# Two of eight dequantisation pieces moved from VectorE to GpSimd in a decoder's opening stage

## The chip, the cores and the metric

The kernel runs on one core of a Trainium2 chip. The metric is the device time of one execution in microseconds (us). PE is TensorE (matmuls; PEld its weight loads), DVE is VectorE, ACT is ScalarE, POOL is GpSimd, SP is SyncE, which here only issues DMAs. SBUF is the on-chip working memory, PSUM the memory that matmuls write.

## The reference

A decoder of four layers on x of 8 sequences of 128 tokens with 256 features. Each layer adds a self-attention, a cross-attention (or what stands for it) and a feed-forward part, each behind a layer norm. What matters here is the feed-forward part of the second layer, whose weights come packed, two 4-bit codes to an integer, with a scale for each block of 32:

```python
NVFP4_LUT = [0, .5, 1, 1.5, 2, 3, 4, 6, -0, -.5, -1, -1.5, -2, -3, -4, -6]
def dequant_nvfp4(W_packed, scales, block=32):
    low = W_packed & 15
    high = W_packed >> 4 & 15
    idx = jnp.stack([low, high], axis=-1).reshape(N, -1)
    vals = NVFP4_LUT[idx]
    vals = vals.reshape(N, K // block, block) * scales[:, :, None]
...
out = (gelu(x @ Wg.T) * (x @ Wu.T)) @ Wd.T      # Wg, Wu, Wd dequantised, 2048 x 256 each
```

## The kernel before

The program has two parts with a barrier of all engines (`clear()`) between them. The first part prepares data once. The second is a loop of two turns, each over four sequences, in which all layers run; it reads the dequantised weights (`f_weights` in the trace, `f1` in the code) through the ring buffer, and nothing in it starts before the barrier.

In the first part DVE works through one list: the ternary weights of the first attention (L569 to L592), the rounding of two weight matrices (L596), the keys of a cross-attention (L599 to L605), some small tables (L608 to L626), a split of the keys into bf16 parts for eight blocks (`split_k`, L320 to L340), the rounding of the values (L633 to L641), and then the decoding of the packed weights. PE's matmuls and ACT's copies run beside this list and feed it; DVE waits for them by semaphores.

The packed weights are cut into eight pieces of 128 partitions by 768 integers, with 768 scales each. `decode` turns a piece into two chunks of 768 values. It is written once for both engines, with two different beginnings: DVE takes the codes apart with shifts on 16-bit integers, POOL with float arithmetic (multiply, round by adding and subtracting a large constant, compare); from L400 on the two do the same. Constants at the head of the file say how many pieces each engine takes: POOL the first `POOL_PIECES`, DVE the other `DVE_PIECES`. Before the change POOL takes none, and has nothing else to do in the first part but one memset.

Each engine has its own two input buffers, outputs and intermediates (`pool_mem` in the ring, `O`, `acts` and `tmp`; `dve_mem` in the arena's tail, `scratch` and `QTX`). SP loads the first two pieces of `pool_mem` at the head of its queue, whatever the constants are, and the first two of `dve_mem` when the weights of L596 are ready (`p_w3q`). ACT stores DVE's pieces to `f1` and loads the next ones; SP does the same for POOL's:

```python
for i in range(POOL_PIECES):
    sp.wait_ge(S("g_out"), i + 1)
    store_piece(sp, pool_mem, i, i, S(f"g_st{i % 2}"))
    if i + 2 < POOL_PIECES:
        load_piece(sp, pool_mem, i + 2, i + 2, S(f"g_ld{i % 2}"))
```

DVE's pieces come last in its list, so the barrier follows the last of them, a few memsets (L653 to L656) and the store of the last piece. In `decode` D and N (Q and R on POOL) record an instruction; D and Q also wait for it to end, on the same engine.

Of the kernel before, what the change touches and what calls it, by code (L numbers as in the profile page):

```python
# [39 lines left out]

F1_CHUNKS, F2_CHUNKS, F3_CHUNKS = 16, 6, 17
CH = 3 * EC * P
POOL_PIECES, DVE_PIECES = 0, 8
RING = 3


# [1872 lines left out]
```

How the kernel before makes its waits and increments, by code:

```python
        def step(eng, ins, name):  # L296
            counts[name] = counts.get(name, 0) + 1
            ins.then_inc(S(name), 1)
            eng.wait_ge(S(name), counts[name])
# [118 lines left out]
        def pool_pieces(pool, n):  # L419
            def Q(ins, name="g_pool"):
                step(pool, ins, name)
            def R(ins, name="g_pool"):
                signal(ins, name)
            for i in range(n):
                pool.wait_ge(S(f"g_ld{i % 2}"), 32 * (i // 2 + 1))
                if i >= 2:
                    pool.wait_ge(S(f"g_st{i % 2}"), 32 * (i // 2))
                Q(decode(pool, Q, R, pool_mem, i), "g_out")
# [16 lines left out]
            @block.sync  # L447
            def _(sp):
                sp.dma_start(keep[:], ap["pk_keep"]).then_inc(S("p_ldk"), 16)
                sp.dma_start(const[:], ap["pk_const"]).then_inc(S("p_ld"), 16)
                sp.dma_start(arena[:, 0:width(PACKS["pro"])], ap["pk_pro"]).then_inc(S("p_ldw"), 16)
                for i in range(2):
                    load_piece(sp, pool_mem, i, i, S(f"g_ld{i}"))
                sp.wait_ge(S("p_w3q"), 1)
                for i in range(2):
                    load_piece(sp, dve_mem, i, POOL_PIECES + i, S(f"f_ld{i}"))
                for i in range(POOL_PIECES):
                    sp.wait_ge(S("g_out"), i + 1)
                    store_piece(sp, pool_mem, i, i, S(f"g_st{i % 2}"))
                    if i + 2 < POOL_PIECES:
                        load_piece(sp, pool_mem, i + 2, i + 2, S(f"g_ld{i % 2}"))
```

## Time and profile before

| | |
|---|---|
| median of 3 runs | 2167.67 us (2166.19 to 2169.19) |
| the profiled execution: its time | 2167.67 us |
| the profiled execution: its span, first to last instruction | 2165.7 us |
| mean granted clock of TensorE | 0.864 of full speed |
| busy: PE, PEld, DVE, ACT, POOL | 1626.7, 953.8, 1397.0, 737.1, 201.9 us |
| decoding of the eight pieces on DVE | 88.66 to 156.16 us |
| first load behind the barrier issued | 160.88 us |

A time is that of a whole execution; the span is what the trace covers. "Busy" sums the time in which an engine runs an instruction that counts. Times inside the trace count from the first instruction. In a row of the trace L320 is line 320 of the kernel. Many lines are those of a helper, so that one line stands for work in several places.

### The profile page before, as it was taken

What the parts mean: (1) busy time and instruction counts of PE and PEld (TensorE: products, weight loads), DVE (VectorE), ACT (ScalarE), POOL (GpSimd) and SP (SyncE); (2) the same over time, 40 slices, a digit from 0 to 9 for tenths busy, and PEclk for the clock granted to TensorE, in tenths of its full rate; (3) what the DMA queues carried; (4) which work ended last, traced back from release to release, by engine and by line L of the source; (5) the groups of instructions that cost most, each with busy time, mean ns of one, the idle gap of its engine ahead of it and who ended that gap; (6) DMA issues with size and microseconds to landing.
All of it is one profiled execution on the core that took longest, in us unless ns stands there. A gap on an engine that the chain in (4) does not pass through costs nothing. (4 is left out here: it accounts for less than half of the span.)

```text
span 2165.7 us, 27050 instructions
## 1 busy us (share of the span) xinstructions
PE 1626.7 (75%) x9994; PEld 953.8 (44%) x10018; DVE 1397.0 (65%) x3148; ACT 737.1 (34%) x1187; POOL 201.9 (9%) x327
## 2 busy tenths in 40 slices
PE   5306686699897777667795777589998777775888
PEld 3204454222455545455453554322255544553644
DVE  6997555788446747677444674688745765676643
ACT  1302331599423203233210331189822401331310
POOL 0001200000002302112000120000000230121100
PEclk9557788699999998888897888789999989987999
DMA  3142001000020110000022000000012002000012
GB/s 142 43 162 81 1 2 37 0 1 1 18 80 23 59 44 20 33 1 2 15 73 107 1 1 15 22 1 1 1 54 66 18 41 64 28 6 0 1 48 64
DMA packets 23924, 74.59 MB, mean 34 GB/s; under 512 B 2288, under 2 KB 6768, under 8 KB 21744
## 3 DMA queue, kind: packets, MB, share of 16 engines
q1 hardware_dynamic: 18576, 59.72, 8.3%
q10 hardware_dynamic: 5216, 13.11, 1.7%
q8 instruction: 82, 1.34, 0.3%
q14 instruction: 50, 0.41, 0.1%
HBM read 65.48 MB, written 7.34 MB: 34 GB/s over the span
## 5 line engine op out<-in xcount | busy, mean ns | idle before, releaser
L938 PE MATMUL PS<-acts,ring 128*128 128x512 f32 (+1 forms) x624 | 286.9, 605 | 4.7 <-ACT acts L1189 2.7
L780 PE MATMUL PS<-const,acts 128*128 128x128 f32 x256 | 59.2, 395 | 230.6 <-DMA acts<-in_ctx 86.9
L1189 ACT COPY acts<-PS 128x512 f32<-128x512 f32 x84 | 49.2, 586 | 478.5 <-PE PS L780 478.2
L1268 ACT ACTIVATE scratch<-PS,log 128x512 int16<-128x512 f32 x256 | 197.2, 964 | 4.5 <-PE PS L1043 2.7
L1677 DVE TENSOR_REDUCE XNM<-PS 128x1 f32<-128x1024 f32 x128 | 156.6, 1223 | 40.6 <-PE PS L1029 39.2
L1260 ACT ACTIVATE scratch<-PS,XNM 128x1024 bf16<-128x1024 f32 x128 | 176.8, 1382 | 10.0 <-DVE XNM L1677 9.7
L938 PEld LDWEIGHTS PS<-acts,ring 128*128 128x128 f32 (+1 forms) x624 | 118.7, 192 | 131.4 <-issue 121.3
L804 PE MATMUL PS<-arena,acts 128*128 128x256 f32 (+2 forms) x512 | 172.7, 497 | 2.5 <-DVE tmp L1864 2.1
L1336 POOL TENSOR_TENSOR rstd<-rstd,half_neg 128x4 f32<-128x4 f32 x30 | 30.2, 1008 | 1508.4 <-DVE rstd L1423 1377.0
L1204 ACT COPY QTX<-PS 96x1024 bf16<-96x1024 bf16 x96 | 92.1, 1009 | 213.2 <-PE PS L825 213.2
L847 PE MATMUL PS<-QTX 96*128 96x128 bf16 x1536 | 150.5, 231 | 11.4 <-DVE QTX L1485 11.4
L780 PEld LDWEIGHTS PS<-const,acts 128*128 128x128 f32 x256 | 43.9, 202 | 246.3 <-issue 140.0
L847 PEld LDWEIGHTS PS<-QTX 96*128 96x128 bf16 x1536 | 118.0, 104 | 57.7 <-issue 31.3
L1492 DVE TENSOR_REDUCE NM<-PS 128x4 f32<-128x512 f32 x192 | 122.9, 686 | 21.3 <-PE PS L847 18.9
L804 PEld LDWEIGHTS PS<-arena,acts 128*128 128x128 f32 x512 | 108.4, 223 | 60.6 <-issue 43.1
L1225 ACT ACTIVATE scratch<-PS 128x512 f32<-128x512 f32 x192 | 99.1, 602 | 96.0 <-PE PS L879 96.0
L1754 DVE SCALAR_TENSOR_TENSOR tmp<-tmp,PS 128x512 f32<-128x512 f32 (+1 forms) x46 | 31.6, 687 | 152.0 <-ACT tmp L1293 102.7
L843 PE MATMUL PS<-constb 128*128 128x512 bf16 x256 | 106.6, 417 | 29.5 <-DVE QTX L1485 29.5
L825 PE MATMUL PS<-constb,QS 128*96 128x128 bf16 x768 | 65.8, 253 | 55.8 <-DVE QS L324 44.1
L1042 PE MATMUL PS<-QTX,KTX 96*128 96x512 bf16 x256 | 100.6, 393 | 6.8 <-ACT scratch L1268 4.4
L1029 PE MATMUL PS<-KTX,QTX 96*128 96x512 bf16 x256 | 84.0, 414 | 12.8 <-ACT scratch L1260 8.9
L1043 PE MATMUL PS<-XMT,constb 128*128 128x512 bf16 x234 | 89.7, 384 | 0.0
(332 smaller groups left out, 2891.3 us busy)
## 6 DMA issues: line engine op xcount, KB each, us to landing
ring<-in_f SPq DMA_DIRECT2D x46, 384.0 KB, 3.0
ring<-f_weights SPq DMA_DIRECT2D x32, 384.0 KB, 3.1
f_weights<-scratch ACTq DMA_DIRECT2D x16, 384.0 KB, 2.8
QTX<-in_toeplitz SPq DMA_DIRECT2D x2, 2048.0 KB, 8.0
arena<-in_pk_l3f SPq DMA_DIRECT2D x2, 1673.0 KB, 6.7
arena<-in_f_codes ACTq DMA_DIRECT2D x6, 384.0 KB, 4.2
arena<-in_pk_l2a SPq DMA_DIRECT2D x2, 1152.0 KB, 5.1
arena<-in_pk_l0f SPq DMA_DIRECT2D x2, 1056.0 KB, 7.8
```

Of the source, the lines that this page charges most:

```text
L780: mm = pe.transpose(PS[:, g // 2, at:at + P], src(g, c), ident)
L804: mm = pe.matmul(o, src[:, c, g * P:(g + 1) * P], w[:, c, n0:n1], start=c == 0, stop=c == w.shape[1] - 1)
L843: pe.matmul(PS[:, 4 + c], identb, spread(partb(name), 1, 4), start=True, stop=False, skip_group_check=True)
L847: mm = pe.matmul(PS[:, 4 + c, j * P:(j + 1) * P], a, b, start=j == 0 and not CAUSAL[k], stop=True, skip_group_check=True)
L938: mm = pe.matmul(PS[0:m, F_UP[i % 2][u]], w[:, u * E + c * P:u * E + c * P + m], src[:, c], start=c == 0, stop=c == EC - 1)
L1042: pe.matmul(o, KTX[0:PR, h, kb * P:(kb + 1) * P], QTX[0:PR, h], start=True, stop=False)
L1204: A(act.copy(QT[0:PR, g % 2, 8 * s:8 * s + 8].rearrange("p h t -> p (h t)"), psb(s)[0:PR, :]), "a_qT")
L1225: A(act.activation(PT[:, c * 512:(c + 1) * 512], PS[:, 4 + c], ACT.Exp), "a_exp")
L1260: A(act.activation(JUNK[:, i % 2], PS[:, ROWS[i % 2]:ROWS[i % 2] + 2].rearrange("p b f -> p (b f)"), ACT.Exp, bias=XNM[:, h % 2, g:g + 1], ...
L1268: A(act.activation(EX[:, i % 2, m], PS[:, 4 + m], ACT.Exp, bias=log255[:]), "x_eb")
L1492: (D if c == 3 else N)(dve.tensor_reduce(NM[:, 0, 4 * c:4 * c + 4], PS[:, 4 + c].rearrange("p (j t) -> p j t", j=4), AX.X, ALU.max, negate ...
L1677: D(dve.tensor_reduce(XNM[:, h % 2, g:g + 1], PS[:, ROWS[i % 2]:ROWS[i % 2] + 2] .rearrange("p b f -> p (b f)"), AX.X, ALU.max, negate=Tru ...
```

## The change

Two constants. POOL decodes pieces 0 and 1, DVE the pieces 2 to 7.

```diff
 F1_CHUNKS, F2_CHUNKS, F3_CHUNKS = 16, 6, 17
 CH = 3 * EC * P
-POOL_PIECES, DVE_PIECES = 0, 8
+POOL_PIECES, DVE_PIECES = 2, 6
 RING = 3
```

This is what POOL runs for a piece and DVE doesn't (768 words a partition; `n`, `mag`, `factor`, `val` and `over` hold 1536 values):

```python
D(e.tensor_scalar(c, mem["codes"][i % 2].bitcast(I32), 1.0, 0.0, ALU.mult, ALU.add))
D(e.tensor_scalar(rest, c, 1.0 / 16.0, -15.0 / 32.0, ALU.mult, ALU.add))
D(e.tensor_scalar(words(n, 1), rest, MAGIC, MAGIC, ALU.add, ALU.subtract))
D(e.tensor_scalar(rest, words(n, 1), -16.0, None, ALU.mult))
D(e.tensor_tensor(words(n, 0), rest, c, ALU.add))
D(e.tensor_scalar(factor, n, 8.0, -8.0, ALU.is_ge, ALU.mult))
D(e.tensor_tensor(mag, n, factor, ALU.add))
N(e.tensor_scalar(factor, factor, 0.125, 0.5, ALU.mult, ALU.add))
```

Behind it come, on either engine, two `tensor_scalar` and three `tensor_tensor` of 1536 elements, and six `tensor_tensor` of 256 that multiply by the scales.

## Rows read from the trace of the kernel before

**Rows 1.** The page: busy us with share and instructions; ended-last chain by engine.
```profile
PE 1626.7 (75%) x9994; PEld 953.8 (44%) x10018; DVE 1397.0 (65%) x3148; ACT 737.1 (34%) x1187; POOL 201.9 (9%) x327
...
PE 26%; DVE 11%; ACT 5%; issue 3%; DMA 1%; POOL 1%; DVEq 0%; SPq 0%; ACTq 0%; POOLq 0%
```

**Rows 2.** Stretches: us, busy PE, PEld, DVE, ACT, POOL, clock, DMA share, GB/s.
```profile
49.40:88.66 39.26, 14.27 (x134) 12.71 (x134) 35.73 (x89) 15.35 (x10) 0.00 (x0) 0.65 0.00 1
88.66:156.16 67.50, 4.68 (x32) 2.83 (x32) 65.59 (x136) 4.69 (x8) 0.00 (x0) 0.50 0.43 152
```

**Rows 3.** Order of time, the decode on DVE: start, us, engine, line, operation.
```profile
88.66 0.56 DVE L393 CAST scratch<-arena 128x768 int16<-128x768 int32 x1
...
155.74 0.42 DVE L414 TENSOR_TENSOR scratch<-QTX,acts 128x256 f32<-128x256 bf16 x1
...
160.88 0.41 SPq L719 DMA_DIRECT2D acts<-in_x  x1
```

**Rows 4.** Order of time, DVE from 22 to 51 us; in brackets idle before, releaser.
```profile
22.54 1.22 DVE L344 TENSOR_REDUCE small<-arena 128x4 f32<-128x1024 f32 x1
...
26.93 1.23 DVE L596 TENSOR_TENSOR arena<-arena,small 128x1024 f32<-128x1024 f32 x1
...
34.81 2.29 DVE L599 TENSOR_TENSOR scratch<-PS,arena 128x2048 f32<-128x2048 f32 x1 [6.66 <-PE PS L484]
...
37.14 2.29 DVE L344 TENSOR_REDUCE small<-scratch 128x128 f32<-128x2048 f32 x1
...
49.42 0.69 DVE L608 COPY w<-PS 128x512 f32<-128x512 f32 x1 [1.57 <-PE PS L500]
```

**Rows 5.** DMA issues from 0 to 20 us: count, size, us to landing.
```profile
ring<-in_f_scales SPq DMA_DIRECT2D x1, 384.0 KB, 12.6
```

**Rows 6.** Order of time, POOL's instructions that DVE didn't hold up.
```profile
197.25 0.31 POOL L321 TENSOR_TENSOR res<-scratch,KS 128x64 f32<-128x64 f32 x1
...
259.00 0.62 POOL L339 COPY KS<-KS 128x512 bf16<-128x512 bf16 x1
...
260.15 0.40 POOL L320 CAST KS<-acts 128x256 bf16<-128x256 f32 x1
260.63 0.67 POOL L321 TENSOR_TENSOR res<-acts,KS 128x256 f32<-128x256 f32 x1
...
736.36 1.07 POOL L1371 TENSOR_TENSOR scratch<-acts 128x512 f32<-128x512 f32 x1 [3.84 <-PE PS L1114]
```

**Rows 7.** Order of time, DVE alone (187, 199 us) and with POOL beside it.
```profile
187.06 0.43 DVE L322 CAST QS<-res 128x512 bf16<-128x512 f32 x1
...
199.57 0.18 DVE L321 TENSOR_TENSOR NM<-NM,NMS 128x16 f32<-128x16 f32 x1
...
256.10 0.50 DVE L321 TENSOR_TENSOR res<-acts,QS 128x256 f32<-128x256 f32 x1
256.41 0.72 POOL L321 TENSOR_TENSOR res<-acts,KS 128x256 f32<-128x256 f32 x1
256.63 0.78 DVE L322 CAST QS<-res 128x512 bf16<-128x512 f32 x1
...
686.66 2.48 DVE L1492 TENSOR_REDUCE NM<-PS 128x4 f32<-128x512 f32 x4 [0.94 <-PE PS L847]
...
689.41 0.62 POOL L339 COPY KS<-KS 128x512 bf16<-128x512 bf16 x1
689.41 0.63 DVE L321 TENSOR_TENSOR NM<-NM,NMS 128x16 f32<-128x16 f32 x1
```

**Rows 8.** Order of time, DVE's first split cast, and its longest reduce.
```profile
54.53 0.29 DVE L320 CAST KS<-scratch 128x256 bf16<-128x256 f32 x1
...
74.47 4.42 DVE L633 TENSOR_REDUCE small<-QTX 128x4 f32<-128x4096 f32 x1
```

**Rows 9.** Order of time, DVE and POOL on small tiles beside each other.
```profile
192.73 0.43 DVE L321 TENSOR_TENSOR res<-scratch,QS 128x256 f32<-128x256 f32 x1
192.87 0.45 POOL L321 TENSOR_TENSOR res<-scratch,KS 128x64 f32<-128x64 f32 x1
```

## The prediction

> **What bounds the kernel now.** I read the page first: the share of each engine and the chain that ended last [rows 1]. They say that the whole kernel is mostly TensorE and that POOL is nearly idle, which would make POOL look like free room. But the change touches only the stage ahead of the barrier, so the second view is the table of busy time by stretch for that stage [rows 2]. The reader is to see there that from 88.66 to 156.16 us DVE is busy 65.59 of 67.50 us while PE is busy 4.68 and POOL 0.00. In this stretch DVE alone sets the end. The third view is the order in time [rows 3]. The first decoded piece begins at 88.66 and the last instruction of the eighth ends at 155.74 + 0.42 = 156.16, so a piece takes 67.50 / 8 = 8.44 us; SP issues the first load behind the barrier at 160.88. The loads of the pieces are never waited for: DVE has 1.91 us without work in 67.50, split over 136 instructions. Ahead of that, the trace in order of time shows two waits of DVE that matter: 6.66 us for PE L484 ahead of L599, and 1.57 us for PE L500 ahead of L608 [rows 4]; from 49.40 to 88.66 DVE is busy 35.73 of 39.26 us, in 89 instructions with a short gap each [rows 2]. So everything that DVE does from 34.81 to 156.16, except for that 1.57, moves the barrier one for one, and everything behind the barrier moves with it.
>
> **What it removes.** Two of DVE's eight pieces: 2 x 8.44 = **16.9 us** off DVE's path [rows 2, 3]. The four loads of the two POOL buffers at the head of SP's queue are made before too, unused (they are not behind the constant), so they add no traffic; on ACT's queue two load pairs and two stores of DVE's pieces go, and the two stores come back on SP's queue. SP has nothing else to do between its loads for DVE and the barrier, so its new waits on `g_out` hold up nobody. ACT's last store follows DVE's last piece as before. These queue changes I cost at nothing: the DMA share is 0.00 from 49.40 to 88.66 and 0.43 in the decode [rows 2], and the cover is DVE's work up to its last piece.
>
> **What it adds: POOL's two pieces.** On POOL a piece is 19 instructions: 8 `tensor_scalar` (4 of 768 elements, 4 of 1536: 9216 elements) and 11 `tensor_tensor` (768, 4 of 1536, 6 of 256: 8448). POOL can start once piece 0 has landed; SP issues its loads within the first 3 us and the scales take 12.6 us to land [rows 5], so about 15.5 us. The nearest durations [rows 6], of instructions that nothing held up: COPY of 512 in 0.62 us and CAST of 256 in 0.40, so 0.86 ns an element and 0.18 us fixed; `tensor_tensor` of 64, 256 and 512 in 0.31, 0.67 and 1.07 us, so 1.56 ns (from 256 to 512) to 1.88 ns (from 64 to 256) an element. For `tensor_tensor` I take 1.70, between. `tensor_scalar` is not to be seen on POOL. It reads one tensor, which puts it nearest to COPY, but here it does two operations on each element. I take 1.10 ns, and keep 0.86 and 1.88 as its ends. A piece is then 8448 x 1.70 = 14.4 plus 9216 x 1.10 = 10.1, 24.5 us, and with 19 times 0.18 us fixed and 0.08 us between two instructions (260.15 + 0.40 to 260.63, [rows 6]) it takes 29.4 us of POOL, two of them 59 us. Started at 15.5 and with turns lost to DVE they are over near 95 us, well before DVE would end. So POOL's own time is hidden. What it does to DVE is not.
>
> **What that costs DVE.** This is the term that decides. Where the two engines work together in the trace of before, they take turns [rows 7]. POOL's `tensor_tensor` of 256 starts at 256.41, and DVE's CAST behind it, 0.43 us when alone (187.06), takes 0.78: 0.35 us lost. At 689.41 a DVE `tensor_tensor` of 16 elements, 0.18 us when alone (199.57), takes 0.63 beside a POOL COPY of 512: 0.45 lost. Against 256 x 1.56 = 0.40 and 512 x 0.86 = 0.44 us, DVE loses about POOL's time by the element, with none of the fixed part. Behind a small POOL CAST it loses less (L321 takes 0.50 us at 256.10, and 0.43 in [rows 9]), so I take off 0.1 us an instruction. A piece on POOL then costs DVE 24.5 - 1.9 = 22.6 us, two 45.2 us, as long as DVE is running instructions of the two kinds that lost time, one input and output both in SBUF, or two inputs in SBUF. Nearly all of its work from POOL's start to 88.66 is of these kinds.
>
> The Trainium skill, page "SBUF — State Buffer", section "Who interferes with whom", says that POOL and DVE share one pair of ports, held by one instruction for its whole length while the other stands still. Its kinds of DVE instruction are the ones above; on the length these rows disagree, since 0.35 lost is about half of POOL's 0.67 to 0.72 us. By that rule the sum below would end 11 us higher (it is the third rival).
>
> What is to be taken off the 45.2: POOL's time that meets DVE idle or in an instruction that isn't touched. DVE's reduces from PSUM take 2.48 us for four, 0.62 each, while POOL works beside them (686.66, [rows 7]); I take both kinds, reduces and reads of PSUM, as untouched. So the wait of 6.66 us; the reduce of 1.22 us; L599, which reads PSUM, and the reduce at 37.14, 4.58 us together less 0.35 us for each of two POOL instructions (fixed part, gap and the 0.1), 3.9; the wait of 1.57; and the two copies of L608 out of PSUM, 2 x 0.69 with a gap, less 0.35, 1.1 [rows 4]. Together 14.5 us. The wait of 6.66 can be used up because PE's L484 needs nothing of DVE's, and the weights that DVE hands over at 28.16 (L596) are first asked for by PE L500, whose end DVE waits for until 49.42. DVE loses 45.2 - 14.5 = 30.7 us, and is given 16.9.
>
> **Sum:** +30.7 - 16.9 = **+13.8 us**. Span 2165.7 + 13.8 = 2179.5; this execution took 2.0 us more than its span, so 2181.5. Its time, 2167.67, is also the median of the three runs. Behind the barrier I cost nothing: the same loads begin from the same state, with PE at the low clock of 0.50 for some 70 us before it, as before [rows 2].
>
> **Ends.** Low: 1.56 and 0.86 ns give 21.1 - 1.9 = 19.2 a piece, 38.4 - 14.5 - 16.9 = +7.0, 2174.7. High: 1.88 for both gives 33.2 - 1.9 = 31.3 a piece; POOL is then still at work at the reduce of 4.42 us (L633) [rows 8], which is free, so 62.6 - 14.5 - 4.1 - 16.9 = +27.1, 2194.8. The page "GPSIMD Engine Reference" of the Trainium skill, section "Performance versus the Vector engine", gives 4497 ns for a `tensor_tensor` of 2048 elements, 2.2 ns an element; by it the two-input part would be 18.6 in place of 14.4 us a piece and the sum 8.4 us higher. The trace stays below it: 1.07 us for 512.
>
> **Rivals.**
> 1. *Faster: POOL is the one that waits.* Beside its smallest instructions DVE keeps its time: 0.43 us at 192.73, while POOL's `tensor_tensor` of 64 stretches from 0.31 to 0.45 [rows 9]. If DVE won as a rule, POOL's pieces would be nearly free: 2167.7 - 16.9 = 2150.8. Against it stand 0.78 and 0.63 us in rows 7. It decides below 15.7 us lost a piece, (16.9 + 14.5) / 2; my low end is 19.2. Chance 0.12.
> 2. *No change.* Loss and gain cancel within 4.3 us, about 0.2%, which is what a measurement of this kernel can tell from no change. That wants 13.5 to 17.9 us a piece, so a rate below every row, or more untouched DVE work than I counted. 2167.7. Chance 0.08.
> 3. *Whole instructions are held.* DVE also loses POOL's fixed part: 24.5 + 19 x 0.18 = 28 us a piece instead of 22.6, 11 us more: 2192.5. For it speaks only that large instructions are not in the rows. Chance 0.10.
> 4. *POOL's `tensor_scalar` is slow.* With compares, and with int32 in and float out, it may cost twice `tensor_tensor`'s highest rate, 3.8 ns. Then 35.0 + 14.4 - 1.9 = 47.5 a piece, and 95.0 - 14.5 - 4.1 - 16.9 = +59.5: 2227. POOL then works into DVE's decode, but still ends before it. Chance 0.08.
>
> **How the numbers follow.** My forecast, in its own range of 2174 to 2196, has 0.62. Slower is forecast, rival 3 and rival 4: 0.80; same 0.08; faster 0.12. The range of 2171 to 2205 takes in the forecast with both ends, rival 3 and a part of what lies between them and rivals 2 and 4, and leaves out rival 1, most of rival 4 and the lower part of rival 2.
>
> **What the profile after would show.** Right: POOL busy some 60 us or more before the barrier, first at about 15.5; DVE's `tensor_copy` of its own first piece beginning near 119 us in place of 88.66; DVE's casts of L320 to L324 stretched from 0.29 us [rows 8] to 1 to 3 us where a large POOL instruction falls on them, its reduces unchanged; the six pieces at 8.44 us each; SP L719 near 174.7. Wrong, if the first DVE piece begins by 105 us (then POOL's load on DVE was smaller than the gain), if the six pieces are themselves stretched (POOL slower than I took it), or if the time behind the barrier moves by more than a microsecond.

## The result and the profile after

The changed kernel takes 2202.39 us (median of 5 runs, 2198.85 to 2203.76), the kernel before 2168.55 in runs on the same chips; the ratio is 1.0158, 95% interval 1.0146 to 1.0171. It is 34 us slower. The forecast was 13.8 us slower, 2181.5, in a range of 2171 to 2205: the sign and the range held, the size was off by a factor of two and a half. The time lies above the forecast's own range (2174 to 2196) and above its high end (2194.8); only the margin kept for the rivals takes it in.

The page of the changed kernel has POOL up from 201.9 to 294.7 us of busy time and DVE, which decodes two pieces fewer, up from 1397.0 to 1438.5 [rows 1]:

```profile
PE 1636.9 (74%) x10018; PEld 959.6 (44%) x10018; DVE 1438.5 (65%) x3114; ACT 737.8 (33%) x1187; POOL 294.7 (13%) x365
```

The table by stretch of the changed kernel, columns as in [rows 2], cut where POOL's first piece begins and ends, where its second ends, and at the two ends of DVE's decode:

```profile
15.50:67.10 51.60, 29.09 (x94) 19.07 (x94) 50.21 (x28) 8.31 (x14) 50.44 (x19) 0.88 0.14 47
67.10:110.90 43.80, 4.36 (x37) 3.96 (x38) 42.74 (x31) 3.73 (x2) 42.63 (x20) 0.50 0.05 18
110.90:137.40 26.50, 9.99 (x94) 8.83 (x92) 24.68 (x53) 11.17 (x6) 0.00 (x0) 0.56 0.08 30
137.40:188.10 50.70, 4.68 (x32) 2.83 (x32) 49.19 (x102) 4.70 (x8) 0.00 (x0) 0.50 0.40 140
```

Read DVE's instruction counts. In the second stretch DVE is "busy" 42.74 of 43.80 us and gets through 31 instructions, mostly casts and subtractions of 256 elements that take 0.29 to 0.43 us alone. Busy time here is time spent standing. The last stretch is the six pieces: 50.70 / 6 = 8.45 us each, against 8.44 before. Nothing of the loss lies in the decode itself.

The order of time of the changed kernel, DVE and POOL side by side, and the two marks that answer to [rows 3]:

```profile
26.93 5.39 POOL L389 TENSOR_SCALAR acts<-acts 128x1536 bf16<-128x1536 bf16 x1
27.12 4.97 DVE L348 TENSOR_TENSOR arena<-arena,small 128x1024 f32<-128x1024 f32 x1
...
38.80 2.29 DVE L599 TENSOR_TENSOR scratch<-PS,arena 128x2048 f32<-128x2048 f32 x1
...
76.02 5.39 POOL L389 TENSOR_SCALAR acts<-acts 128x1536 bf16<-128x1536 bf16 x1
76.05 5.51 DVE L320 CAST KS<-scratch 128x256 bf16<-128x256 f32 x1
...
137.39 0.56 DVE L393 CAST scratch<-arena 128x768 int16<-128x768 int32 x1
...
192.75 0.41 SPq L719 DMA_DIRECT2D acts<-in_x  x1
```

A cast that takes 0.29 us alone [rows 8] takes 5.51 beside one POOL instruction. L599, which reads PSUM, keeps its 2.29 us [rows 4], and the wait of 6.66 us ahead of it is gone, used up. DVE's first piece begins at 137.39 in place of 88.66, 48.7 us late, and the first load behind the barrier is issued at 192.75 in place of 160.88: 48.7 - 16.9 = 31.8. The other 2 of the 34 us lie behind the barrier.

POOL's second piece, whose instructions hardly wait, is the view that the prediction lacked:

```profile
67.21 0.83 POOL L384 TENSOR_SCALAR tmp<-ring 128x768 f32<-128x768 int32 x1
68.13 0.83 POOL L385 TENSOR_SCALAR acts<-tmp 128x768 f32<-128x768 f32 x1
69.04 2.79 POOL L386 TENSOR_SCALAR acts<-acts 128x768 bf16<-128x768 f32 x1
71.91 2.14 POOL L387 TENSOR_SCALAR acts<-acts 128x768 f32<-128x768 bf16 x1
...
84.66 1.53 POOL L391 TENSOR_SCALAR acts<-acts 128x1536 bf16<-128x1536 bf16 x1
86.27 5.38 POOL L400 TENSOR_SCALAR tmp<-acts 128x1536 bf16<-128x1536 bf16 x1
91.73 5.39 POOL L401 TENSOR_SCALAR acts<-acts 128x1536 bf16<-128x1536 bf16 x1
97.20 3.08 POOL L402 TENSOR_TENSOR acts<-acts,tmp 128x1536 bf16<-128x1536 bf16 x1
```

L391 and L400 have the same size, type and engine, and differ by a factor of 3.5. What differs is the pair of operations: multiply and add in L384, L385 and L391; add and subtract in L386, multiply alone in L387, compare and multiply in L389 and L401, subtract and maximum in L400.

### The profile page after: what moved, and what is told of

Read it like the earlier page. It is cut to its first block and busy times, and to the rows that moved or that the text cites. A ratio compares the mean times of both kernels' runs of the same rounds, so it can differ in the third digit from the quotient of the medians.

```text
span 2203.6 us, 27072 instructions
## 1 busy us (share of the span) xinstructions
PE 1636.9 (74%) x10018; PEld 959.6 (44%) x10018; DVE 1438.5 (65%) x3114; ACT 737.8 (33%) x1187; POOL 294.7 (13%) x365
## 5 line engine op out<-in xcount | busy, mean ns | idle before, releaser
L1492 DVE TENSOR_REDUCE NM<-PS 128x4 f32<-128x512 f32 x192 | 122.7, 686 | 20.5 <-PE PS L847 18.1
L1754 DVE SCALAR_TENSOR_TENSOR tmp<-tmp,PS 128x512 f32<-128x512 f32 (+1 forms) x46 | 31.6, 687 | 152.8 <-ACT tmp L1293 102.7
L1043 PE MATMUL PS<-XMT,constb 128*128 128x512 bf16 x256 | 98.5, 385 | 0.0
```

Source lines behind the costliest of these rows:

```text
L1043: pe.matmul(o, partb("onesb"), XMT[:, h % 2], start=False, stop=True)\
L1492: (D if c == 3 else N)(dve.tensor_reduce(NM[:, 0, 4 * c:4 * c + 4], PS[:, 4 + c].rearrange("p (j t) -> p j t", j=4), AX.X, ALU.max, negate ...
```

## The experiments

In what follows "the mark" is the issue of the first load behind the barrier. The kernel before had a median of 2166.29 us in the runs beside the first four experiments, 2168.39 beside the next three and 2166.59 beside the last three.

**The two halves of the change apart.** Added work alone: both constants are set to `2, 8`, DVE's pieces start at 0 again, POOL's are not stored.

```diff
-POOL_PIECES, DVE_PIECES = 2, 6
+POOL_PIECES, DVE_PIECES = 2, 8
...
-                    store_piece(sp, pool_mem, i, i, S(f"g_st{i % 2}"))
```

> DVE decodes all eight pieces again (as before), POOL decodes its two as well but stores nothing, so this is the added work alone; the result is unchanged. Theory A (POOL's work only slows DVE through what they share, and the two parts of the change add up): the first load behind the barrier goes from 160.88 to 192.75 + 16.9 = 209.6 us, the time to some 2168.5 + 48.8 + 2 = 2219 us. Theory B (part of the loss comes from the moved stores on SP's queue or from the shorter decode on DVE): clearly under 205 us for the first load.

Measured: the mark at 209.62, 2217.6 us, ratio 1.0235 (1.0218 to 1.0252). Less the 16.9 us of two pieces the mark would be 192.7, and the changed kernel's is 192.75. Neither the moved stores nor the shorter decode has a part in it.

Removed work alone, with pieces 0 and 1 left out:

```diff
-POOL_PIECES, DVE_PIECES = 0, 8
+POOL_PIECES, DVE_PIECES = 0, 6
...
-                                src = f1[i]
+                                src = f1[max(i, 4)]
```

> DVE decodes six pieces, POOL none; pieces 0 and 1 are left out, and the second feed-forward part reads chunk 4 in place of chunks 0 to 3. This is the removed work alone. Theory A: first load behind the barrier at 160.88 - 16.9 = 144.0 us, time 2151.6 us. Theory B (the six pieces run into their loads or stores once the DMA queues are re-cut): more than 145.5 us.

Measured: the mark at 142.90, 2151.04 us, ratio 0.9928 (0.9912 to 0.9945). The gain of 16.9 us was sized rightly at the mark. (It is 1.1 us earlier than 144.0, 1.0 of that because this execution begins its decode at 87.62 and not at 88.66; see "Where POOL runs".) Of the 18.0 us that the mark moves, 15.3 arrive in the time.

**One piece.** The constants are set to `1, 7`.

> POOL decodes one piece, DVE seven; computation unchanged. Theory A (the loss is as long as POOL's piece, whose tensor_scalar are slow): in the changed kernel DVE is 14.9 us late at L618 when POOL's first piece ends, so the first load behind the barrier comes at 160.88 + 14.9 - 8.4 = 167.4 us and the time is near 2175 us. With the rates of the prediction (22.6 us a piece, 14.5 free, 8.4 gained) it would be 160.6 us and no change of the time.

Measured: the mark at 167.43, 2176.9 us, ratio 1.0048 (1.0031 to 1.0064). Already one piece costs more than it gives, although it alone has the wait of 6.66 us and L599 to hide behind.

**The operations.** Every `tensor_scalar` of POOL becomes a multiply and an add, so that POOL's two pieces hold other values:

```diff
-                D(e.tensor_scalar(words(n, 1), rest, MAGIC, MAGIC, ALU.add, ALU.subtract))
-                D(e.tensor_scalar(rest, words(n, 1), -16.0, None, ALU.mult))
+                D(e.tensor_scalar(words(n, 1), rest, 1.0, 0.0, ALU.mult, ALU.add))
+                D(e.tensor_scalar(rest, words(n, 1), -16.0, 0.0, ALU.mult, ALU.add))
...
-                D(e.tensor_scalar(factor, n, 8.0, -8.0, ALU.is_ge, ALU.mult))
+                D(e.tensor_scalar(factor, n, 8.0, -8.0, ALU.mult, ALU.add))
```

and L400 and L401 likewise (here L402 and L403).

> As the changed kernel, but every tensor_scalar of POOL is a multiply and an add (sizes, types, tiles and order the same), so POOL's two pieces come out with other values. Theory A (POOL is slow on the other pairs of operations): L386, L389, L400 and L401 fall to the 0.83 us of 768 and 1.53 us of 1536 that L385 and L391 show, a piece takes about 29 us of POOL in place of 43 to 51, DVE loses about 22 us a piece, the first load behind the barrier comes near 174 us and the time is near 2183 us, which is what was forecast. Theory C (size, type or the place in the sequence makes those four slow): nothing changes, 192.75 and 2202 us.

Measured: the mark at 171.06, 2181.19 us, ratio 1.0065 (1.0048 to 1.0082). In the order of time of this kernel the five costly ones have the rate of multiply and add (L387 too, 0.83 us), and DVE begins its decode at 115.75, 3 us before the 119 us that the prediction named:

```profile
58.52 0.87 POOL L386 TENSOR_SCALAR acts<-acts 128x768 bf16<-128x768 f32 x1
...
62.27 1.47 POOL L389 TENSOR_SCALAR acts<-acts 128x1536 bf16<-128x1536 bf16 x1
...
68.55 1.47 POOL L402 TENSOR_SCALAR tmp<-acts 128x1536 bf16<-128x1536 bf16 x1
...
115.75 0.56 DVE L393 CAST scratch<-arena 128x768 int16<-128x768 int32 x1
```

The operations account for 137.39 - 115.75 = 21.6 of the 48.7 us. The time is that of the forecast, 2181.5, but in part by luck: the mark is 3.6 us before the 174.7 that was worked out, and 2179.8 - 171.06 = 2008.7 us lie behind it where the kernel before has 2004.8.

**The forms by themselves, and what they hold.** A bench stands ahead of DVE's list, and the list waits for it:

```diff
+                Q(pool.tensor_scalar(fo, fi, 1.0, 0.0, ALU.mult, ALU.add))
+                Q(pool.tensor_scalar(fo, fi, 1.0, 1.0, ALU.add, ALU.subtract))
...
+                for t in range(15):
+                    pool.memset(half_neg[:, 0:1], -0.5).then_inc(S("mk"), 1)
+                    if t < 5:
+                        Q(pool.tensor_scalar(bo, bi, 1.0, 2.0, ALU.is_equal, ALU.mult))
...
+                    pool.wait_ge(S("dk"), t + 1)
```

> The kernel before with a bench ahead of DVE's list, while DVE waits: POOL runs each form once, 768 elements in f32 and 1536 in bf16, with DVE idle. Then 15 pairs: POOL starts an instruction of 1536 elements (five times a compare and multiply, five times multiply and add, five times a tensor_tensor), and DVE, after a reduce of 384 that keeps it off the start, runs in turn a CAST of 256 SBUF to SBUF, a tensor_tensor of 256 with both inputs in SBUF, a COPY of 256 from PSUM, a reduce of 256, and a tensor_tensor of 256 with one input in PSUM. Theory A (the pair of operations sets POOL's rate): multiply and add 0.83 us for 768 and 1.47 for 1536 whatever the type; add and subtract, mult without a second operation, compare and multiply, subtract and max at 2.1 to 2.8 us for 768 and about 5.4 for 1536. Theory C (the type or the tile does): the f32 forms of 768 alike, and the bf16 forms of 1536 alike. For the pairs, theory D (the shared part is held while POOL moves elements, longer for who also writes through it): the CAST ends with POOL's instruction, 0.3 us after it, the tensor_tensor of two SBUF inputs about 1.4 us earlier beside the compare form, the other three keep their own 0.3 to 0.45 us. Theory E (a whole instruction is held for all kinds): the last three are delayed too.

Measured, in one profiled execution (its time, 2277.94 us, contains the bench). POOL with DVE idle: L571 and L572 multiply and add (int32 and f32 in), L573 add and subtract, L574 add and add, L575 multiply and subtract, L576 multiply alone, all of 768; L579 multiply and add, L580 compare and multiply, L583 multiply alone, of 1536:

```profile
18.73 0.83 POOL L571 TENSOR_SCALAR acts<-ring 128x768 f32<-128x768 int32 x1 [17.79 <-DMA O<-in_f_scales]
19.64 0.83 POOL L572 TENSOR_SCALAR tmp<-acts 128x768 f32<-128x768 f32 x1
20.55 2.80 POOL L573 TENSOR_SCALAR tmp<-acts 128x768 f32<-128x768 f32 x1
23.44 2.79 POOL L574 TENSOR_SCALAR tmp<-acts 128x768 f32<-128x768 f32 x1
26.31 2.79 POOL L575 TENSOR_SCALAR tmp<-acts 128x768 f32<-128x768 f32 x1
29.18 2.14 POOL L576 TENSOR_SCALAR tmp<-acts 128x768 f32<-128x768 f32 x1
...
34.73 1.47 POOL L579 TENSOR_SCALAR acts<-acts 128x1536 bf16<-128x1536 bf16 x1
36.28 5.39 POOL L580 TENSOR_SCALAR acts<-acts 128x1536 bf16<-128x1536 bf16 x1
...
52.70 4.10 POOL L583 TENSOR_SCALAR acts<-acts 128x1536 bf16<-128x1536 bf16 x1
```

Of the `tensor_scalar` forms tried only multiply-then-add is fast; even multiply and subtract is slow, and a multiply with no second operation is slower than one with an added zero. The pairs beside the slow compare form (L591), DVE's instruction in each:

```profile
68.93 5.39 POOL L591 TENSOR_SCALAR acts<-acts 128x1536 bf16<-128x1536 bf16 x1
...
69.66 4.80 DVE L610 CAST V<-scratch 128x256 bf16<-128x256 f32 x1
...
74.65 5.38 POOL L591 TENSOR_SCALAR acts<-acts 128x1536 bf16<-128x1536 bf16 x1
...
75.38 3.62 DVE L612 TENSOR_TENSOR scratch<-scratch 128x256 f32<-128x256 f32 x1
...
80.88 0.42 DVE L614 COPY scratch<-PS 128x256 f32<-128x256 f32 x1
...
86.37 0.42 DVE L616 TENSOR_REDUCE small<-scratch 128x1 f32<-128x256 f32 x1
...
91.86 0.42 DVE L618 TENSOR_TENSOR scratch<-PS,scratch 128x256 f32<-128x256 f32 x1
```

Reads of PSUM, a reduce, and a `tensor_tensor` with one input in PSUM take 0.42 us, as beside multiply and add; that is the list of untouched instructions on which the 14.5 us rested. The cast ends at 74.46, so if it ran at its own 0.29 once let go, it was let go at 74.17, 0.15 us before POOL's instruction ended (74.32). The `tensor_tensor` of two SBUF inputs (0.42 us alone) ends at 79.00 and was let go at 78.58, 1.45 us before POOL's end (80.03). Beside multiply-and-add and POOL's `tensor_tensor` both kinds are let go 0.14 to 0.15 us before the end.

The slow forms of 768 hold DVE for much less than their length. In POOL's second piece of the changed kernel, beside L386 (add and subtract):

```profile
69.04 2.79 POOL L386 TENSOR_SCALAR acts<-acts 128x768 bf16<-128x768 f32 x1
69.05 0.88 DVE L623 TENSOR_TENSOR bank_w<-small 128x32 f32<-128x32 f32 x1
...
70.82 0.29 DVE L320 CAST KS<-scratch 128x256 bf16<-128x256 f32 x1
...
71.61 0.37 DVE L322 CAST KS<-res 128x256 bf16<-128x256 f32 x1
```

The first of DVE's, 0.22 us alone, was let go at 69.71, 0.67 us into the 2.79 us. The cast at 70.82 keeps its 0.29 us with POOL still at work, and the one at 71.61 is held for 0.08 us, to 0.15 us before POOL's end.

**Where POOL runs.** POOL waits for the end of DVE's list ahead of the decode:

```diff
+                pool.wait_ge(S("p_vi"), 1)
                 pool_pieces(pool, POOL_PIECES)
```

> As the changed kernel, but POOL starts its first piece only when DVE has rounded the values and begins its own pieces (88.66 us in the trace of before); computation unchanged. Nothing on DVE is then untouched: no wait and no reduce or read of PSUM lies beside POOL's work. Theory A (POOL's hold is what counts, and the 14.5 us of untouched time were a real saving): the loss is 48.8 + 14.5 = 63.3 us and the first load behind the barrier comes at 88.66 + 6 x 8.44 + 63.3 + 4.7 = 207 us, time near 2217. Theory F (where POOL runs makes no difference, since its work is the same): 192.75 us and 2202 us. Theory G (POOL itself becomes the last to end, at 88.66 plus two pieces of 43.8 us that DVE does not hold up, 176 us, and its store): near 180 us and 2189 us.

Measured: the mark at 207.68, 2220.24 us, ratio 1.024 (1.0221 to 1.0258). With next to nothing untouched to lie beside, the change costs 207.68 - 192.75 = 14.9 us more. The agreement with 14.5 is closer than the run allows: DVE's decode began at 86.14 in it, 2.5 us earlier than in the kernel before, because the wait for PE L484, ahead of L599, was 3.83 us and not 6.66. From its own start the cost is up to 17.5 us more. So the cover was real, 15 to 17 us of it. POOL itself, done at 182.1, is again not what ends last.

**Help from ACT in place of POOL.** ACT has little to do in DVE's decode, 4.69 of 67.50 us [rows 2]. The kernel before, with the cast of the codes and the sign's factor of each piece moved from DVE to ACT:

```diff
-                D(e.tensor_copy(c16, mem["codes"][i % 2].bitcast(I32)))
+                c16 = c16_of(i)
+                e.wait_ge(S("c_cv"), i + 1)
...
-                N(e.tensor_scalar(factor, sign, -1.0, 0.5, ALU.mult, ALU.add))
...
+                def cast(i):
+                    act.wait_ge(S(f"f_ld{i % 2}"), 32 * (i // 2 + 1))
+                    A(act.copy(c16_of(i), dve_mem["codes"][i % 2].bitcast(I32)), "c_cv")
+
+                def factor(i):
+                    act.wait_ge(S("c_sg"), 2 * (i + 1))
+                    A(act.activation(dve_mem["sign"].bitcast(BF16), dve_mem["sign"].bitcast(I16), ACT.Identity,
+                                     bias=halfc[:, 0:1], scale=-1.0), "c_fc")
```

> The kernel before (POOL no piece, DVE eight) with two instructions of each piece moved from DVE to ACT: the cast of the codes to int16 (L393, 0.56 us) and the sign's factor (L398, 0.56 us, 0.48 from start to start). Computation unchanged. ACT copies cost DVE nothing if ACT shares nothing with it. By the rows of before a piece on DVE goes from 8.44 to 8.44 - 0.59 - 0.48 = 7.37 us, eight 8.6 us less: the first load behind the barrier near 152.4 us and the time near 2158 us. Rival: ACT's queue, which also stores and loads the pieces, is late with the factor of each piece (about 1.5 us of ACT behind the issue of four DMAs), and DVE waits at L404: then 0 to 2 us a piece come back and the time stays at 2160 to 2170 us.

Measured: the mark at 151.38; 2164.39 us against 2168.39, ratio 0.9979 (0.997 to 0.9988), the fastest version that computes everything. A piece takes 7.38 us (two take 94.83 to 109.59 in its trace) and DVE's instructions keep their lengths beside ACT's. Of the 9.5 us that the mark moves, 8.5 are the shorter pieces and the rest an earlier start of the decode (87.45); about 4 arrive at the end. The time lies in the range of the rival and not near the 2158 us expected, but not by the rival's mechanism, since DVE's longest wait for ACT in the decode is 0.16 us: the loss lies behind the mark.

**What lies behind the barrier.** After the mark come 2004.8 us in the kernel before, and 2203.6 - 192.75 = 2010.9 in the profiled execution of the changed one.

> The kernel before, profiled once more, to see how far one profiled execution may stand from another: the start of DVE's decode (88.66 us), the first load behind the barrier (160.88) and what follows it to the end (2004.8 us). Theory H (what follows the barrier varies by itself with the granted clock of TensorE): it lies between 2000 and 2010 us here too. Theory I (the changed kernels have a longer part behind the barrier for a reason of their own): 2004.8 within 1 us, while they show 2007 to 2013.

Measured: decode from 88.71, mark 160.92, 2004.8 us behind it; 2167.0 us, ratio 1.0001 (0.9992 to 1.0011). These two profiled executions of one kernel agree to 0.1 us.

> The kernel before with five more memsets of 1.85 us each (start to start) at the end of DVE's first part, and no POOL work: a pure delay of the barrier of 9.3 us. Theory J (a delay of the barrier moves the rest one for one): time of before + 9.3 us. Theory K (the rest also gets 2 to 5 us longer once the barrier is moved, as in the changed kernels): + 11 to 14 us.

> The same with 17 memsets: a pure delay of the barrier of 31.5 us, nearly the 31.9 of the change. Theory J: time of before + 31.5 us, against the + 33.8 measured for the change. Theory K: + 33.5 to 36.5, so that the change's surplus is explained without POOL.

Both by `for _ in range(5):` (17 in the second) ahead of DVE's closing `memset(V[:], 0.0)`. A memset took 2.26 us from start to start and not 1.85, and both begin the decode 0.9 us earlier (87.82, 87.79), so the marks moved by 10.2 and 37.2 us (171.09, 198.16) and not by 9.3 and 31.5. The times rose by 10.9 and 37.3 (2177.44 and 2203.89 against 2166.59; ratios 1.0056 with 1.0039 to 1.0073, and 1.0171 with 1.0154 to 1.0188), and 2003.6 and 2004.0 us lie behind the marks. A delay alone passes through one for one. The kernels with POOL pieces have 2008.7 to 2010.9 behind the mark, the ACT version 2012.9, the one with six pieces 2006.6. In the changed kernel a part of that shows in the third self-attention: the stretch of 10 us that begins 530 us after the mark, in the kernel before and the changed one, and in the ACT version (columns as in [rows 2], the last but two is TensorE's granted clock):

```profile
690.88:700.88 10.00, 9.13 (x145) 7.06 (x143) 7.67 (x19) 6.20 (x9) 4.08 (x7) 1.00 0.01 2
```

```profile
722.75:732.75 10.00, 9.70 (x129) 7.73 (x126) 7.28 (x17) 5.72 (x9) 4.07 (x7) 0.79 0.01 2
```

```profile
681.38:691.38 10.00, 9.66 (x118) 7.88 (x117) 6.53 (x15) 5.38 (x9) 5.00 (x9) 0.68 0.01 2
```

With the padding of 37 us the clock is 1.00 there as before. So in the changed kernel some time of TensorE at its low level comes with the changed code and not with the delay. It is not the whole account: the multiply-and-add kernel and the one with six pieces have 1.00 in this stretch too, with 2008.7 and 2006.6 us behind the mark. What makes the clock rise later, and where the rest is lost, is open.

## Why the prediction was right in its sign and wrong in its size

- **What is removed, 16.9 us:** right. Six pieces at 8.45 us, and the run without them moves the mark by 18.0, of which 1.0 is an earlier start.
- **The mechanism:** right. DVE stands for most of the time of POOL's instructions, in turn with them, for casts, copies, `tensor_scalar` and two SBUF inputs, and not for reduces and reads of PSUM. POOL's own time is hidden.
- **The step that failed is POOL's `tensor_scalar`, 1.10 ns an element.** It was taken from COPY and CAST, as the nearest one-input rows, "and keep 0.86 and 1.88 as its ends". For multiply and add COPY was a good neighbour (1.46 us for 1536 on POOL in the bench, against 1.47), but the upper end was too low for five of the eight: multiply and add runs at 1.1 ns an element at 768 and 0.96 at 1536 with the fixed part, but L386, L389, L400 and L401 take 3.5 to 3.6, and L387 takes 2.8. The eight together take 24.3 us in place of 10.1 and 1.4 fixed; a piece takes 43.7 us of POOL in place of 29.4. The rival that named this (slow compares, at 3.8 ns for all of it) had half of the mechanism and a chance of 0.08: compares are slow, but so are add and subtract and a lone multiply, and int32 in, its other reason, is not (L384, 0.83 us). At 2227 it was too dear, since three of the eight are fast. At the mark the sum missed by 31.9 - 13.8 = 18.1 us: 21.7 are the operations (192.75 - 171.06), less 3.6 that its other terms had too much.
- **`tensor_tensor` at 1.70 ns:** close. 1.80 us for 768 and 3.08 for 1536 are 1.67 ns an element from one to the other; the eleven take 18.4 us in place of 16.4.
- **What DVE loses of it:** close, by a wrong reading of the rows. With all of POOL's `tensor_scalar` at the fast rate DVE was 27.1 us late (115.66 for 88.56 at L641) where 30.7 were worked out. The prediction took [rows 7] to say that DVE loses POOL's time without the fixed part, about half of a small instruction. But DVE's cast there began 0.22 us behind POOL's `tensor_tensor` (256.63, 256.41) and was let go at 256.98, 0.15 us before that one's end; beside the COPY at 689.41 it was 0.17 us. The hold of one instruction is nearly whole. The Trainium skill, page "SBUF — State Buffer", section "Who interferes with whom", says that the other engine blocks fully for the whole instruction; for casts beside multiply and add and beside the forms of 1536 these runs agree to 0.15 us, while a `tensor_tensor` with two SBUF inputs was let go 1.45 us before the end of the slow compare form, and beside L386 of 768 a cast ran in the middle of it. The third rival, the same rule, fell by its price and not by its rule: its 11 us did not come on top. In POOL's second piece of the multiply-and-add kernel (56.69 to 85.38) 19 instructions take 28.7 us; with the cover of 14.5 an estimated (27.1 + 14.5) / 2 = 20.8 are lost, so 0.42 us of DVE's work gets through for each, about one instruction of 0.29 to 0.43 us, where one of POOL's ends and the next begins. The sum had 29.4 - 22.6 = 6.8, or 0.36 each, for another reason.
- **The cover of 14.5 us:** right to within some 3 us. Taking it away cost 14.9, or up to 17.5 from that run's own start.
- **Behind the barrier, nothing:** missed by 2 us in the medians (33.8 less 31.9) and by 6 in the profiled execution.
- **Rivals:** "POOL waits" and "no change" fell with the first view. Their break-even, 15.7 us lost a piece, stood at half of the (48.7 + 14.5) / 2 = 31.6 that a piece costs.

## What to carry to other kernels

An idle POOL is not free room for work beside DVE: elementwise work in SBUF on POOL cost DVE some 0.7 of its time here (31.6 of 43.7 us a piece) where DVE casts, copies or takes two inputs from SBUF, so it pays only as far as it lies under DVE's waits, reduces and reads of PSUM, and only if the work is longer on DVE than what DVE then loses. Price a POOL instruction by its pair of operations and not by its number of inputs, and write its `tensor_scalar` as multiply, then add, where the numbers allow it. Ask first whether ACT can take the step: it stretched none of DVE's instructions here, though only 4 of the 9.5 us reached the end.

## What the runs showed of the hardware that was not expected

- POOL's `tensor_scalar` of 1536 in bf16: 1.47 us for multiply and add, 4.10 for multiply alone, 5.39 for compare and multiply; of 768, 0.83, 2.14 and, for add and subtract, 2.79 to 2.80, the same with f32 or int32 in for the first, bf16 or f32 in for the second and bf16 or f32 out for the third.
- POOL lets a DVE `tensor_tensor` with two SBUF inputs go 1.45 us before the end of a slow `tensor_scalar` of 1536, a cast only 0.15 us before it. A slow `tensor_scalar` of 768 (2.79 us) lets it go after 0.67 us, and a cast of 256 ran in its middle unstretched.
- Between profiled executions without POOL work ahead of it DVE's decode began between 86.14 and 88.71 us. The wait for PE L484 accounts for it, 3.83 us in the first and 6.68 in the last. In the changed kernel and in the one with the added work alone DVE's delay uses the wait up, and the decode begins at 137.39 and 137.46. Elsewhere a difference of marks below 2.5 us is not to be read.
